# Identity plus W written into every expert's matrix, in place of a product with W for all tokens

### What does this kernel compute?

```python
logits = jnp.clip(xt @ gate_w.T, -50.0, 50.0)
top_w, top_idx = jax.lax.top_k(logits, 2)
rw = jax.nn.softmax(top_w, axis=-1)                  # the two weights of a token sum to 1
deltas = jax.nn.softmax(expert_atom_weights, axis=-1) @ atoms
weighted = deltas * jax.nn.sigmoid(importance)
rows = mask_idx // H
cols = mask_idx % H
vals = jnp.einsum('tk,tks->ts', rw, weighted[top_idx])
xg = xt[:, cols]
contrib = jax.ops.segment_sum((xg * vals).T, rows, num_segments=H)
out = xt @ W.T + contrib.T
# the layer then takes _layernorm(x + out)
```

### Which lines change?

In attention GpSimd now reads W in 16 pieces of 128 x 128, adds the identity to the four pieces on the diagonal, and copies each piece 8 times over, one for each expert, into a buffer (`spread`) that lies in the space of `x_raw`; SyncE writes each to `s_dram`. The loads of the next batches of x, which use that space, and the entries and scatters are placed later. The four blocks of products with W in the cross stage go, with W's split and the sums in `base`. The experts stage has no `base` to add: the first of a token's two results is multiplied by its weight alone.

```diff
     at += [(t + 4 * g + 5.6, "pv", r, g), (t + 4 * g + 7.75, "o_t", r, g)]
...
-    at += [(1.6 + 1.6 * n, "zero", n) for n in range(ZERO_DMAS + 1)]
-    at += [(19.1, "entry_in", 0), (21.1, "entry_w", 0)]
+    at += [((7.0 if n < 8 else 15.0) + 3 * n, "fill", n) for n in range(PIECES * KC)]
+    at += [(8 * PER_BATCH * b - 33.0, "load_x", b) for b in range(1, B)]
+    at += [(29.1, "entry_in", 0), (31.1, "entry_w", 0)]
     for g in range(CHUNKS // EG):
-        at += [(24.3 + 5 * g, "entry_v", g), (26.7 + 5 * g, "entry_s", g)]
-        at += [(31.3 + 5 * g + n, "scatter", EG * g + n) for n in range(EG)]
+        at += [(34.3 + 9 * g, "entry_v", g), (36.7 + 9 * g, "entry_s", g)]
+        at += [(66.5 + 1.6 * (EG * g + n), "scatter", EG * g + n) for n in range(EG)]
...
+            def load_piece(n):
+                if n >= 2:
+                    sp.wait_ge(spread_done, n - 1)
+                sp.dma_start(w_piece[:, n % 2], w_t[n // PIECES * P:(n // PIECES + 1) * P, n % PIECES * ROWS_S:(n % PIECES + 1) * ROWS_S]
+                             ).then_inc(w_piece_in[n % 2], 16)
...
+                if kind == "load_x":
+                    sp.wait_ge(x_hi_done, r)
+                    sp.wait_ge(x_lo_done, r)
+                    sp.wait_ge(x_lo_pool, 1)
+                    for i in range(2):
+                        sp.wait_ge(filled[i], 16 * (r - 1) * PIECES * KC // 4)
+                    sp.dma_start(x_raw[:], x_t[r].rearrange("(k p) t -> p k t", p=P)).then_inc(x_loaded, 16)
...
+                if kind == "fill":
+                    if r == 0:
+                        load_piece(0)
+                        load_piece(1)
+                        sp.dma_start(s_dram[D * D:].rearrange("(p b) e -> p (b e)", p=P), c.zeros[:]).then_inc(zeroed, 16)
+                    sp.wait_ge(spread_done, r + 1)
+                    rows = s_dram[r // PIECES * P * D:(r // PIECES + 1) * P * D].rearrange("(p q n) e -> p q n e", p=P, q=PIECES)
+                    sp.dma_start(rows[:, r % PIECES], spread[:, r % 2]).then_inc(filled[r % 2], 16)
+                    if r + 2 < PIECES * KC:
+                        load_piece(r + 2)
...
                 if kind == "scatter":
                     if r == 0:
-                        pool.wait_ge(zeroed, 16 * (ZERO_DMAS + 1))
+                        pool.wait_ge(zeroed, 16)
+                        for i in range(2):
+                            pool.wait_ge(filled[i], 16 * PIECES * KC // 2)
...
+                if kind == "fill":
+                    half = 1 + 2 * r // (PIECES * KC)
+                    pool.wait_ge(w_piece_in[r % 2], 16 * (r // 2 + 1))
+                    if r // PIECES == r % PIECES:
+                        pool.tensor_tensor(w_piece[:, r % 2], w_piece[:, r % 2], c.id_f[:], ALU.add).then_inc(eye_done, 1)
+                        pool.wait_ge(eye_done, r // PIECES + 1)
+                    pool.wait_ge(x_hi_done, half + 1)
+                    pool.wait_ge(x_lo_done, half + 1)
+                    if r >= 2:
+                        pool.wait_ge(filled[r % 2], 16 * (r // 2))
+                    pool.tensor_copy(spread[:, r % 2], w_piece[:, r % 2].unsqueeze(2).broadcast_to([P, ROWS_S, E])).then_inc(spread_done, 1)
...
     def last_part(b):
-        return rows("x2_w", b) + [("logit_t", b)]
+        return [("logit_t", b)]
...
-                    weights(2, on_sb[:, 1], wf_hi[:], wf_in, 16)
...
-                    low(on_sb[:, 1], wf_hi[:], wf_lo[:])
-                    dve.wait_ge(w_hi_done, 4)
...
-                if kind == "x2_w":
-                    dve.wait_ge(full[bank], nth + 1)
-                    dve.tensor_tensor(base[:, TILES * b + step[2]], ps[bank][:], x_sb[:, b % 2, step[2]], ALU.add).then_inc(base_done, 1)
...
-                if kind in ("o_proj", "mix", "x2_w"):
+                if kind in ("o_proj", "mix"):
...
-                dve.scalar_tensor_tensor(out=slot, in0=yg[:, i % YG, m], scalar=w_top[:, m, i:i + 1], in1=slot if m else base[:, i],
-                                         op0=ALU.mult, op1=ALU.add).then_inc(added, 1)
+                if m == 0:
+                    dve.tensor_scalar(slot, yg[:, i % YG, 0], w_top[:, 0, i:i + 1], None, ALU.mult).then_inc(added, 1)
+                else:
+                    dve.scalar_tensor_tensor(out=slot, in0=yg[:, i % YG, 1], scalar=w_top[:, 1, i:i + 1], in1=slot,
+                                             op0=ALU.mult, op1=ALU.add).then_inc(added, 1)
```

More of the change, by code:

```diff
@@ L35 @@
 J = 2 * TOK // P + E - 1
-ZERO_COLS, ZERO_REP = 256, 4
-ZERO_DMAS = D * D * E // (P * ZERO_COLS * ZERO_REP)
+PIECES = 4
+ROWS_S = D // PIECES
 NEG = -1e30
@@ L62, in __init__ @@
         self.id_f = sb("id_f", [P, P], F32)
-        self.zeros = sb("zeros", [P, ZERO_COLS], F32)
+        self.zeros = sb("zeros", [P, NS * E // P], F32)
 class Routing:
@@ L118, in later, with attention @@
     return [step for *_, step in sorted(out)]
-def attention(nc, c, x_t, wq_t, wk_t, wv_t, parts_dram, o_dram, idx_row, idx_col, atoms, eaw, imp_t, s_dram):
+def attention(nc, c, x_t, wq_t, wk_t, wv_t, parts_dram, o_dram, idx_row, idx_col, atoms, eaw, imp_t, w_t, s_dram):
     plan, times = attention_plan()
@@ L150, in attention @@
         parts = sb("parts", [P, 2, 3, T], BF16)
+        w_piece = sb("w_piece", [P, 2, ROWS_S], F32)
+        spread = x_raw[:].rearrange("p k t -> p (k t)").rearrange("p (n r e) -> p n r e", n=2, e=E)
         rest = sb("rest", [P, T], F32)
@@ L203, in attention @@
         o_stored = [sem(f"o_stored{i}") for i in range(2)]
-        eaw_in, imp_in, col_in, row_in, atoms_in = sem("eaw_in"), sem("imp_in"), sem("col_in"), sem("row_in"), sem("atoms_in")
-        eaw_max, eaw_exp, imp_exp, soft_done = sem("eaw_max"), sem("eaw_exp"), sem("imp_exp"), sem("soft_done")
+        gates_in, row_in, atoms_in = sem("gates_in"), sem("row_in"), sem("atoms_in")
+        eaw_max, gates_exp, soft_done = sem("eaw_max"), sem("gates_exp"), sem("soft_done")
         entry_link, same_done, dup_done, entry_ready = sem("entry_link"), sem("same_done"), sem("dup_done"), sem("entry_ready")
-        zeroed, entry_added = sem("zeroed"), sem("entry_added")
+        w_piece_in = [sem(f"w_piece_in{i}") for i in range(2)]
+        filled = [sem(f"filled{i}") for i in range(2)]
+        eye_done, spread_done, zeroed, entry_added = sem("eye_done"), sem("spread_done"), sem("zeroed"), sem("entry_added")
         block = ctx.enter_context(nc.Block())
@@ L251, in _ @@
                          ones_b[:].unsqueeze(1).broadcast_to([3, STACKS * HR * T // P, P])).then_inc(ones_done, 16)
-            sp.dma_start(ew[:], eaw).then_inc(eaw_in, 16)
-            sp.dma_start(imp[:].rearrange("p c e -> p (c e)"), imp_t).then_inc(imp_in, 16)
-            sp.dma_start(col_i[:], idx_col).then_inc(col_in, 16)
+            sp.dma_start(ew[:], eaw).then_inc(gates_in, 16)
+            sp.dma_start(imp[:].rearrange("p c e -> p (c e)"), imp_t).then_inc(gates_in, 16)
+            sp.dma_start(col_i[:], idx_col).then_inc(gates_in, 16)
             load_entries(0)
@@ L257, in _ @@
                 kind, r = step[:2]
-                if kind == "split_x" and r + 1 < B:
-                    sp.wait_ge(x_hi_done, r + 1)
-                    sp.wait_ge(x_lo_done, r + 1)
+                if kind == "load_x":
+                    sp.wait_ge(x_hi_done, r)
+                    sp.wait_ge(x_lo_done, r)
                     sp.wait_ge(x_lo_pool, 1)
-                    sp.dma_start(x_raw[:], x_t[r + 1].rearrange("(k p) t -> p k t", p=P)).then_inc(x_loaded, 16)
+                    for i in range(2):
+                        sp.wait_ge(filled[i], 16 * (r - 1) * PIECES * KC // 4)
+                    sp.dma_start(x_raw[:], x_t[r].rearrange("(k p) t -> p k t", p=P)).then_inc(x_loaded, 16)
                 if kind in ("proj_q", "proj_k"):
@@ L361, in _ @@
                     act.wait_ge(eaw_max, 1)
-                    act.activation(ew[:], ew[:], ACT.Exp, bias=st[:, 0:1], accum_out=st[:, 1:2]).then_inc(eaw_exp, 1)
-                    act.wait_ge(imp_in, 16)
-                    act.activation(imp[:], imp[:], ACT.Exp, scale=-1.0).then_inc(imp_exp, 1)
+                    act.activation(ew[:], ew[:], ACT.Exp, bias=st[:, 0:1], accum_out=st[:, 1:2]).then_inc(gates_exp, 1)
+                    act.activation(imp[:], imp[:], ACT.Exp, scale=-1.0).then_inc(gates_exp, 1)
                 if kind == "score_exp":
@@ L456, in _ @@
                 if kind == "entry_in":
-                    dve.wait_ge(eaw_in, 16)
+                    dve.wait_ge(gates_in, 48)
                     dve.tensor_reduce(st[:, 0:1], ew[:], AX.X, ALU.max, negate=True).then_inc(eaw_max, 1)
                 if kind == "entry_w":
-                    dve.wait_ge(eaw_exp, 1)
+                    dve.wait_ge(gates_exp, 1)
                     link(dve.reciprocal(st[:, 2:3], st[:, 1:2]))
                     dve.tensor_scalar(ew[:], ew[:], st[:, 2:3], None, ALU.mult).then_inc(soft_done, 1)
-                    dve.wait_ge(imp_exp, 1)
```

(53 more changed lines are left out.)

### Where does the old version spend its time?

How to read it: one execution, slowest core, us unless ns; L and a number is a source line. 1 busy time by engine, 2 the same in 40 slices (tenths; PEclk the granted TensorE clock), 3 DMA queues, 4 the chain that set the end, 5 groups by cost and what they waited for, 6 DMA issues and landing times. The chain is left out here.

```text
span 981.3 us, 14946 instructions
## 1 busy us (share of the span) xinstructions
PE 758.6 (77%) x5125; PEld 581.5 (59%) x5125; DVE 573.9 (58%) x1988; ACT 336.3 (34%) x590; POOL 167.7 (17%) x164
## 2 busy tenths in 40 slices
PE   5569899999978989898586888898961289999300
PEld 4446576766756657575365777786750268888300
DVE  5366667677674766666158766757539922222275
ACT  4104343343323444345444132212016623333113
POOL 2000000323333100000001010101002243322384
PEclk9779799899999999999889999999985579999755
DMA  8656777676644554450260402011124355555376
GB/s 267 130 111 170 223 180 194 122 168 119 126 74 78 110 110 108 103 101 26 71 220 21 172 22 77 11 43 43 43 73 149 121 151 163 162 170 150 119 229 210
DMA packets 73356, 121.17 MB, mean 123 GB/s; under 512 B 13827, under 2 KB 43267, under 8 KB 70211
## 3 DMA queue, kind: packets, MB, share of 16 engines
q1 hardware_dynamic: 60691, 101.08, 37.9%
q0 software_dynamic: 10288, 18.75, 8.1%
q10 hardware_dynamic: 2304, 0.40, 0.3%
HBM read 75.66 MB, written 44.04 MB: 122 GB/s over the span
## 5 line engine op out<-in xcount | busy, mean ns | idle before, releaser
L438 DVE CUSTOM_DVE_ANT_0 masked<-ps_s,mask 128x256 bf16<-128x256 f32 (+1 forms) x512 | 171.5, 386 | 135.2 <-PE ps_s L561 128.9
L374 ACT ACTIVATE probs<-ps_e 128x512 f32<-128x512 f32 (+1 forms) x256 | 125.3, 544 | 106.7 <-PE ps_e L587 90.8
L561 PE MATMUL ps_s<-k_st,q_st 96*128 96x256 bf16 (+1 forms) x512 | 88.9, 274 | 32.5 <-DVE n_max L438 25.0
L580 PE MATMUL ps_e<-q_st,k_st 99*128 99x256 bf16 (+1 forms) x512 | 94.5, 266 | 5.7 <-DMA q_st<-m_part 5.0
L326 POOL DMA_INDIRECT s_dram<-e_value,e_index x32 | 49.9, 1560 | 261.4 <-DMA s_dram<-zeros 159.2
L1261 DVE TENSOR_TENSOR l_lo<-ps_x,l_hi 128x512 fp32r<-128x512 f32 x39 | 27.0, 691 | 98.6 <-ACT l_hi L1162 98.6
L561 PEld LDWEIGHTS ps_s<-k_st,q_st 96*128 96x128 bf16 x512 | 36.2, 101 | 57.5 <-DVE n_max L438 36.4
L580 PEld LDWEIGHTS ps_e<-q_st,k_st 99*128 99x128 bf16 x512 | 49.0, 101 | 33.4 <-issue 6.0
L623 PE MATMUL ps_o<-probs,v_sb 128*17 128x256 f32 (+1 forms) x1024 | 62.0, 388 | 0.3 <-ACT probs L374 0.3
L1127 POOL DMA_INDIRECT xg<-x_dram,pair_token x39 | 38.8, 995 | 90.5 <-PE ps_x L1310 76.2
L843 ACT ACTIVATE t_hi<-ps_c 128x512 fp32r<-128x512 f32 x48 | 24.8, 614 | 84.0 <-PE ps_c L986 84.0
(11 more groups left out here) (231 smaller groups left out, 1558.9 us busy)
## 6 DMA issues: line engine op xcount, KB each, us to landing
parts_dram<-parts SPq DMA_DIRECT2D x32, 384.0 KB, 2.6
y_dram<-s_raw SPq DMA_DIRECT2D x39, 256.0 KB, 2.0
s_dram<-zeros SPq DMA_DIRECT2D x16, 512.0 KB, 5.2
s_raw<-s_dram SPq DMA_DIRECT2D x16, 512.0 KB, 4.0
k_st<-parts_dram SPq DMA_DIRECT2D x16, 384.0 KB, 5.6
q_st<-parts_dram SPq DMA_DIRECT2D x16, 384.0 KB, 7.5
x_raw<-in_x_t SPq DMA_DIRECT2D x4, 1024.0 KB, 7.7
k_st<-parts_dram SPq DMA_DIRECT2D x16, 256.0 KB, 8.0
```

Source lines behind the costliest of these rows:

```text
L374: act.activation(probs[:, head % SLOTS, c0:c1], ps_e[e % 3][:, 0:c1 - c0], ACT.Exp).then_inc(exp_done, 1)
L438: last = dve.tensor_tensor_reduce(out=masked[:, s % 2, n * width:(n + 1) * width], in0=ps_s[s % 2][:, n * width:(n + 1) * width], in1=mask ...
L561: mm = pe.matmul(ps[:, n * width:(n + 1) * width], q_st[0:ROWS, r % STACKS, h, i * P:(i + 1) * P], k_st[0:ROWS, r % STACKS, h, (i + 1) * P ...
L580: mm = pe.matmul(ps_e[e % 3][:, c0:c0 + width], k_st[0:MROWS, r % STACKS, h, j * P:(j + 1) * P], q_st[0:MROWS, r % STACKS, h, j * P:j * P ...
```

### What were the times without the change?

| | before |
|---|---|
| median of 3 runs | 983.35 us |
| the profiled execution | 983.21 us, span 981.3 us |
| busy over the span | PE 77%, VectorE 58%, ScalarE 34%, GpSimd 17% |
| 80 to 540 us (mostly attention) | PE busy 401.00 of 460 us, VectorE 297.91 us, GpSimd 57.47 us, DMA share 0.53 |
| 575 to 640 us (cross stage) | PE busy 57.72 of 65 us, VectorE 43.50 us, ScalarE 17.34 us, granted clock 1.00 |
| 640 to 700 us (cross stage) | PE busy 54.28 of 60 us, VectorE 36.98 us, granted clock 1.00 |
| the zeros' DMAs (L274) | 16 of 512 KB, issued from 79.4 to 161.7 us |
| the scatters (L326) | 32, from 173.3 to 323.9 us |

### What happened to the run time?

The edit saved 3.4% of the run time.

The kernel after takes 951.93 us (median of 4 runs, 948.19 to 954.97), the kernel before 984.44 us (4 runs, 982.92 to 989.39). The ratio is 0.966, with a 95% interval of 0.9604 to 0.9715. The profiled execution of after took 949.55 us.

The account below looks back on a forecast made before the run. TensorE was taken to bound the cross stage. Of 45 us of products 35 would return, with 1 us from the small change, against 2 us of cost in attention: 983.35 - 36 + 2 gives 949 us, range 941 to 959.

Parts of the forecast that it names:

- the first two blocks: Cross stage, batches 0 and 1: without the block with W, ScalarE makes the high parts sooner; 9.2 us return in each.
- an earlier turning of the last tiles: End of the cross stage: turning can start at 704.00 us, when the last normalization is ready, not 710.40; 6.4 us.
- a gate result no longer kept waiting: End of the cross stage: the last block kept the gate's turning from 716.88 to 727.27 us; 10.3 us.
- 2 us of cost: Attention: GpSimd's copies hold up some VectorE work and SyncE waits once for the first piece; 2 us added.
- GpSimd's 16 copies: Attention: priced from a GpSimd operation on as many elements at 2.9 us, some 47 us in all.
- The way to the slower side: Attention: every copy stops VectorE and through it TensorE; 47 us added, 36 saved, 994 us; chance of slower 0.03.
- VectorE's idle third: Attention: VectorE had a third of its time free, which speaks against the copies adding their full 47 us.
- W's split and the shorter sum of the last stage: Splitting of W and the last stage's shorter first sum: perhaps 1 us more saved.

### Why was the prediction right?

The forecast was 949 us in a range of 941 to 959; measured were 951.93 us. It was right in its main mechanism. That the profiled run (949.55 us) came out within 1 us of it is partly luck: two misses cancelled, as told below.

**The main cause.** The kernel got faster because 192 matrix products, 44.8 us of TensorE's time, left the path that sets the length of the cross stage, the second of the kernel's three. With those products alone put back on TensorE, multiplying another matrix and with their result thrown away, the kernel took 980.24 us, a ratio of 0.996 to the kernel before. The cross stage from its first gate copy (ScalarE's copy of batch 0's gate result out of PSUM) to its end took 158.6 us, against 157.7 before the change and 128.0 after it. With the changed cross and experts stages beside attention as it was before the change, a kernel whose output lacks the product with W, the time was 951.1 us. So the cross stage's part of the change carries the gain.

**45 us of products, 35 us of gain.** The prediction said that the blocks of products also hid latencies, and priced each. For the first two blocks it expected 9.2 us each of 11.2 (its rows give 9.4), because ScalarE has to finish its exponentials before it can make the next high parts. Measured were 7.9 and 9.0 us, behind idle gaps of TensorE of 2.67 us. The 9.0 is the mechanism at about its predicted size; the 7.9 is the same gap with a clock that fell behind it, where the first four products took 2.04 us and not 1.16. In the trace of a kernel that differs from the changed one only after both gaps, the fall came in the second gap and the two gains were 9.0 and 8.1 us.

**The end of the cross stage.** There it expected 6.4 us from an earlier turning of the last tiles and 10.3 us from a gate result no longer kept waiting (10.4 by its rows), 16.7 us together. Measured were 12.9 us. This term was mis-sized: the prediction moved instructions to an earlier time and kept their durations. But the products had also kept TensorE busy, and so its clock up. After an idle wait of 4.77 us the granted clock was 0.52, that is mostly its 1.2 GHz level, and 16 transposes took 3.65 us and not 1.91, the gate's twelve products 5.26 us and not 3.05. With TensorE kept busy through that wait by repeated small transposes, the stretch from these transposes to the copy of the last gate result fell from 9.68 us to 5.91 us, with the granted clock at 1.00, and the stage's end came within 0.1 us of what the prediction had summed (44.84 - 28.21 = 16.6 us gained). The Trainium skill, "TensorE: Matmul & The Clock Gate", section "Why this matters for your kernels", asks for no long idle gaps between bursts of matrix products, since the clock goes back to half; the trace agrees here for 4.77 us of idle time, and for 2.67 us only in some of the gaps.

**Attention.** The prediction put 2 us of cost on it, because GpSimd's 16 copies would take 2.9 us each and hold up VectorE. The size of a copy was wrong: it took 1.04 us; the 2.9 us came from a subtraction with two inputs, on as many elements, and was no price for a copy of one. The cost could not be seen: with the old attention and the new cross stage the ratio was 0.9698 (0.9658 to 0.9739), with both new 0.966 (0.9604 to 0.9715), intervals too wide to settle 2 us either way. The way to the slower side that it named, in which every copy stops VectorE for its length, was tested with each copy made four times: 50 us more of GpSimd cost some 9 us in the trace, and the kernel took 959.6 us. If the cost grows in proportion, the 16.6 us of the real copies would cost some 3 us, an estimate from that one pair of traces; so the 2 us are neither confirmed nor refuted. VectorE's operations on SBUF alone were stretched (693 to 895 ns), those that read PSUM were not (421 and 686 ns, unchanged). That agrees with the Trainium skill, "GPSIMD Engine Reference", section "Specifications", as far as it goes: it says that GpSimd's way to SBUF is shared with VectorE and contended by VectorE's instructions with two SBUF inputs or in a two-port mode. The operation of 693 ns has two inputs in SBUF; that of 443 ns (576 with the copies repeated) has one, and no run shows in which mode it ran. The prediction's reason was VectorE's idle third; the durations show another, that most of its work beside the copies kept its durations.

**The small change.** It put 1 us on W's split and the shorter sum of the last stage together. From the first split of the context to the first gate copy it is 77.2 us before and 77.4 after, so the split gave nothing. The last stage took 251.8 us before and 249.8 after, but 251.8 us in the run with the products put back, whose last stage is that of after; so the shorter sum (0.75 to 0.49 us for each of 16 tiles) did not give the 2 us. In the four traces without the products the stage took 249.4 to 250.2 us. Why it was 2 us longer in the two traces with them stays open.

**Why the sum held.** In the profiled run the cross stage gave 29.7 us where 35 had been forecast, some 5 us less, mostly by the clock. Attention and the last stage came out 4.9 us shorter where 1 us longer had been forecast. With attention as before, the profile's first gate copy was at 568.27 us, even a little earlier than after the change, so that difference is not the new attention's doing. Open stays what the remainder of the change is worth by itself: the ratio with the products put back, 0.996 (0.9937 to 0.9984), says some 3 us, and no run here names its place.

### What carries over to other kernels?

Work that is taken off TensorE's path is worth its duration less what it was hiding, and both can be read from one timeline: find what the next instruction waits for once the block is gone. Then ask whether TensorE's clock falls in the wait that is left, as it did here in one of 4.77 us every time and in those of 2.67 us in one of two cases; if so, price the instructions behind it at the lower level, or put filler where the block was. And price an operation that moves to GpSimd from a row with the same operation and number of inputs, and its harm to VectorE by the operations that VectorE runs beside it, not by VectorE's free time.

### What did the runs show of the hardware that was not expected?

- An idle gap of TensorE of 2.65 to 2.69 us lowered its clock in one of two cases, in each of four traces: in the trace of after the four products behind it took 2.04 us in batch 0 and 1.16 us in batch 1, in the trace with the filler it was batch 1 that took 2.05 us. The gap of 4.77 us was followed by the lower clock in all three traces that had it: the 16 transposes took 3.65 us after the change, with the old attention and with the copies repeated.
- Repeated transposes of a small result keep the clock up at no cost, if they end when the wait does: 48 of them filled a wait with 5.40 us of work, and the next instruction started at 684.32 us and not at 684.39.
- GpSimd copied 128 x 128 float32 elements into 128 x 1024, each 8 times, in 1.04 us, and subtracted 128 x 1024 elements in 2.9 us.
